# Four affine passes and two roundings of the context path handed from VectorE to ScalarE in a fused transformer kernel

## The chip, the cores and the metric

The kernel runs on one NeuronCore of a Trainium2 chip. The metric is the device time of one execution in microseconds (us). Engines are named as in the profile: PE (TensorE), ACT (ScalarE), DVE (VectorE), POOL (GpSimd), SP (the queue that issues most DMAs).

## The reference, cut to what matters

Two sequences of 512 tokens with 128 channels (`x`) pass four residual blocks, and two contexts of 154 rows with 96 channels (`ctx_768`) feed the first and the third. Before each block the tokens are normalised (layernorm).

```python
x = x + L0_xattn(layernorm(x), ctx_768, ...)   # 16-head attention over the context
x = x + L0_ffn(layernorm(x), ...)              # silu(x Wg) * (x Wu), then Wd; hidden width 384
x = x + L1_xattn(layernorm(x), ctx_768, ...)   # quantised linears, two attention layers, quantised MLP
x = x + L1_ffn(layernorm(x), ...)              # 16-expert weighted q, k, v, causal attention, experts again
```

The change lies in the context side of `L1_xattn`, whose linears are

```python
def bitnet_linear(x, W, b):
    w_scale = max(mean(abs(W)), 1e-5)
    qW = sign(W) * (abs(W) > 0.5 * w_scale)            # ternary weights
    i_scale = max(max(abs(x)), 1e-8) / 127.0           # one number over all of x
    qx = clip(round(x / i_scale), -128, 127)
    return einsum('...i,oi->...o', qx, qW) * (w_scale * i_scale) + b

vis = bitnet_linear(ctx, W_d2v, b_d2v)
image_embeds = bitnet_linear(vis, W_img, b_img)
kv_l = bitnet_linear(image_embeds, W_att_l, b_att_l)   # l = 0, 1
```

So each of three linears in a row needs the largest magnitude of its whole input before it can round it.

## The kernel before, in words

Everything is resident in SBUF, tokens are cut into 8 tiles of 128 (`NT`), 4 to a sequence (`TB`), and PSUM is used as 8 banks of 512 floats. Each engine has its own instruction list, written out by hand in program order in a block of its own (`sp`, `pool`, `act`, `pe`, `v`); the lists meet only in semaphores. An engine never passes over a waiting instruction, so the order of each list is part of the design. SP's queue issues all loads but those of the quantised weights at the start and then waits for results; nothing in it is touched.

The stretch of the change is the second block (the gated MLP, L0_ffn), two sequences with three hidden chunks each, six chunks n = 0 to 5:

- PE (`ffn_step(b, t)`, L947): step 0 turns the normalised tokens of sequence b; steps 1 to 3 make gate and up of one chunk (4 matmul records) and raise `gate`; step 4 makes the down projection (24 matmuls, L955) and raises `ffn`. The order is (0,1), then eight steps (0,2) (0,3) (1,0) (1,1) (0,4) (1,2) (1,3) (1,4), and after each of the eight comes `context_step(2)` to `context_step(9)`. Of these 2, 5 and 8 are the matmuls of the three linears (L899, L900; raising `bn0`, `bn1`, `bn_kv`), 3 and 6 spread the per-partition maxima over all partitions (L891, raising `mxb`, after waiting for `amax`), and 9 turns the keys (waits for `ka`).
- ACT (L588 to L595): for each chunk it waits for `gate`, makes the silu (L592, raising `silu`), and then rounds one expert's weights to the short format (`weight_high`, L565, raising `w_hi`). At n = 2 it also copies the turned tokens of sequence 1 (`take_tokens`, L582). After the loop come `take_tokens(3, 0, 4)` and eight more `weight_high`.
- POOL: `weight_low(e)` (L410) subtracts the rounded weights from the full ones, after `w_hi`; four of them, the reciprocal root for the third layernorm of sequence 0 (L358, L359), two more, and the same root for sequence 1.
- DVE: silu times up (`ffn_step`, L1389, raising `hid`), the residual add (L1393) with the statistics of the next layernorm (L1185, L1188), the ternary weights in pieces of 256 columns (`ternary`, L1325 and L1326), and between them the context path (`context_step`):
  - t = 2: output scale `osc[0]` (L1352), affine pass PSUM to `VIS` (L1354), its maxima (L1355);
  - t = 4: `step_size(1)` (L1340, L1342, L1343: largest, step, reciprocal), rounding to `QV` (`quantise`, L1348), output scale (L1359);
  - t = 5: affine pass to `IMG` (L1362), maxima (L1363), means (L1364, L1365);
  - t = 7: `step_size(2)`, rounding to `QI` (L1348), two output scales (L1370);
  - t = 8: two affine passes to `KA` (L1374).

All six passes are 128 partitions by 308 columns of float32. `link(...)` means that DVE waits for that instruction's own end before the next one starts.

After this stretch the third block begins with the maximum over all tokens, so it is one chain over both sequences; the fourth block is a long run of matmuls (L1128 to L1130) whose first results wait for the expert weights of all tokens.

Of the kernel before, what the change touches and what calls it, by code (L numbers as in the profile page):

```python
# [21 lines left out]
def build(nc, x, ctx_kv, Wq, bq, Wk, bk, Wv, bv, Wo, bo, w_gate, w_up, w_down,  # L22
# [29 lines left out]
    with ExitStack() as stack:  # L52
# [15 lines left out]
        def S(name):  # L68
            if name not in sems:
                sems[name] = stack.enter_context(nc.semaphore(name))  # L70
            return sems[name]
# [3 lines left out]
        def bank(k, n=512, off=0, rows=R):  # L75
            return PS[0:rows, k, off:off + n]
# [394 lines left out]
        def _(act):  # L471
# [89 lines left out]
            def weight_high(e):  # L561
                if e == 0:
                    act.wait_ge(S("ld_we"), 16 * 12)
                    act.wait_ge(S("pv"), NI)
                act.activation(WEh[:, e, :, :], WE[:, e, :, :], ACT.Copy).then_inc(S("w_hi"), 1)  # L565
# [14 lines left out]
            def take_tokens(stage, b, k):  # L580
                act.wait_ge(S(f"ln{stage}_T"), b + 1)
                act.activation(XNT[:, b * T:(b + 1) * T], bank(k), ACT.Copy).then_inc(S(f"ln{stage}_XT"), 1)  # L582
# [2 lines left out]
            take_heads(1)  # L585


            for n in range(B * HC):  # L588
                act.wait_ge(S("gate"), n + 1)
                if n >= 2:  # L590
                    act.wait_ge(S("hid"), n - 1)
                act.activation(SG[:, n % 2, :], bank(2 * (n % 2)), ACT.Silu).then_inc(S("silu"), 1)  # L592
                if n == HC - 1:
                    take_tokens(2, 1, 4)
                weight_high(n)  # L595
            take_tokens(3, 0, 4)
            for e in range(6, 14):
# [567 lines left out]
        def _(v):  # L1165
            chain = [0]

            def link(ins):

                chain[0] += 1  # L1170
                ins.then_inc(S("v_chain"), 1)
                v.wait_ge(S("v_chain"), chain[0])
# [176 lines left out]

            def context_step(t):  # L1350
                if t == 2:
                    link(v.tensor_tensor(osc[:, 0:1], isc[:, 0:1], wsc[:, 0:1], ALU.mult))  # L1352
                    v.wait_ge(S("bn0"), 1)
                    link(v.tensor_scalar(VIS[:, :], bank(7, NC), osc[:, 0:1], cols[:, 2:3], ALU.mult, ALU.add))  # L1354
                    v.tensor_reduce(amax[:, 1:2], VIS[:, :], AX.X, ALU.max, apply_absolute_value=True).then_inc(S("amax"), 1)  # L1355
                if t == 4:
                    step_size(1)
                    quantise(QV[:, :], VIS[:, :], 1, S("qx1"))
                    link(v.tensor_tensor(osc[:, 1:2], isc[:, 1:2], wsc[:, 1:2], ALU.mult))  # L1359
                if t == 5:  # L1360
                    v.wait_ge(S("bn1"), 1)
                    link(v.tensor_scalar(IMG[:, :], bank(7, NC), osc[:, 1:2], cols[:, 3:4], ALU.mult, ALU.add))  # L1362
                    v.tensor_reduce(amax[:, 2:3], IMG[:, :], AX.X, ALU.max, apply_absolute_value=True).then_inc(S("amax"), 1)  # L1363
                    link(v.tensor_reduce(avg[:, :], IMG[:, :].rearrange("p (b k) -> p b k", b=B), AX.X, ALU.add))  # L1364
                    link(v.tensor_scalar(avg[:, :], avg[:, :], 1.0 / NK, None, ALU.mult))  # L1365
                if t == 7:
                    step_size(2)
                    quantise(QI[:, :], IMG[:, :], 2, S("qx2"))
                    for l in range(2):
                        link(v.tensor_tensor(osc[:, 3 + l:4 + l], isc[:, 2:3], wsc[:, 3 + l:4 + l], ALU.mult))  # L1370
                if t == 8:
                    for l in range(2):
                        v.wait_ge(S("bn_kv"), l + 1)
                        v.tensor_scalar(KA[l][:, :, :].rearrange("p b k -> p (b k)"), bank(7 - l, NC), osc[:, 3 + l:4 + l],  # L1374
                                        cols[:, 5 + l:6 + l], ALU.mult, ALU.add).then_inc(S("ka"), 1)

            def ffn_weights():
                v.wait_ge(S("ld_ffn"), 48)
# [21 lines left out]
            for k in range(NI):  # L1400
                row_max(k, 0)
                row_max(k, 1)
                row_max(k, 2)
                if k == 1:
                    step_size(0)
                if k in (3, 5):
                    normalise((k - 3) // 2)
                if k == 4:
                    mean_magnitudes()
                if k == 7:  # L1410
                    add_residual(0)
                row_max(k, 3)
                split_maxima(k)
                if k == 0:
                    context_largest()
                if k == 3:
                    quantise(QC[:, :], cT, 0, S("qx0"))
                if k == 5:
                    for c in range(3):
                        ternary(c)  # L1420
                if k == 6:
                    for c in range(3, 5):
                        ternary(c)
# [16 lines left out]
            context_step(4)  # L1440
            context_step(5)
            ffn_step(0, 4)
            context_step(6)
            ternary(7)
            ffn_step(1, 1)
            context_step(7)
# [1 line left out]
            ffn_step(1, 2)  # L1448
            ternary(9)
            ffn_step(1, 3)  # L1450
            context_step(8)
            ternary(10)
            for i in range(TB):
                ln_norm(3, i)
# [207 lines left out]
```

## Time and profile before

| | us |
|---|---|
| median of 3 runs | 307.52 |
| lowest, highest | 306.49, 308.5 |
| the profiled execution, its own time | 307.57 |
| its span in the trace | 305.8 |
| mean granted TensorE clock | 0.95 of full speed |

The profiled execution's own time is 1.77 us more than its span: that lies around the first and the last recorded instruction. Times in rows are microseconds from the start of the span; in a row of a timeline the first number is the start, the second the time covered by the merged instructions, and the bracket is how long the engine had been idle and what released it. The engines' totals of a page are averages over stages with different limits.

### The profile page before, as it was taken

The page shows a single profiled execution, that of the slowest core. Times are in us where ns is not written, and L with a number is a line of the kernel's source. Part 1 is how long each engine was busy: PE and PEld are TensorE (multiplying, and loading weights), DVE is VectorE, ACT ScalarE, POOL GpSimd, SP SyncE. Part 2 cuts the span into 40 slices and gives each one's busy share as a digit, 9 for nine tenths or more (in the row PEclk, how much of TensorE's full clock was granted, in tenths as well). Part 3 has the DMA queues.
Part 4 walks back from the last instruction along what each step waited for, and adds up shares of the span by engine and source line. Part 5 has one row for each costly group of instructions (what it writes and reads, how often), then busy time and mean ns, then how long its engine had stood idle before and what let it go on. Part 6 is the DMA issues. An engine that isn't in the chain of part 4 may idle for free.

```text
span 305.8 us, 4134 instructions
## 1 busy us (share of the span) xinstructions
PE 251.3 (82%) x1250; PEld 176.4 (58%) x1250; DVE 224.6 (73%) x593; ACT 153.8 (50%) x390; POOL 162.6 (53%) x205
## 2 busy tenths in 40 slices
PE   1649799989869758779887997699999999979981
PEld 0526565555434527566445775486787868757750
DVE  7595677798536799684569878558667776878796
ACT  4125576556653323851528215265656565665761
POOL 5561078744674241493303454676667666663773
PEclk9995699999998999999999979899999999997997
DMA  6599100000000000000000000000000000000000
GB/s 197 107 291 290 29 4 0 0 2 0 1 0 2 0 0 0 2 1 1 2 0 0 2 0 2 0 0 1 0 2 2 0 0 3 0 0 17 20 17 18
DMA packets 16183, 7.76 MB, mean 25 GB/s; under 512 B 3041, under 2 KB 16033, under 8 KB 16161
## 3 DMA queue, kind: packets, MB, share of 16 engines
q1 hardware_dynamic: 14737, 6.40, 8.4%
q10 hardware_dynamic: 1424, 1.10, 1.2%
q8 instruction: 10, 0.16, 0.2%
q14 instruction: 12, 0.10, 0.1%
HBM read 6.97 MB, written 0.52 MB: 25 GB/s over the span
## 4 chain that ended last, share of the span: by engine, by line
PE 45%; DVE 32%; POOL 9%; ACT 6%; issue 4%; DMA 2%; SPq 1%; DVEq 0%; POOLq 0%; ACTq 0%
PE PS L1128 6%; PE PS L1129 6%; PE PS L1130 6%; PE PS L705 4%; POOL PT L396 4%; DVE ACO L1595 4%; PE PS L831 2%; PE PS L784 2%; POOL ACP L453 2%; PE PS L1153 2%; PE PS L817 2%; DVE ACD L1592 2%; DVE hmx L1517 2%; DMA rows_b<-in_L_xattn_bv 2%; DVE mx L1281 2%
## 5 line engine op out<-in xcount | busy, mean ns | idle before, releaser
L453 POOL TENSOR_TENSOR ACP<-ACP,YS 128x384 f32<-128x384 f32 x48 | 48.5, 1011 | 17.2 <-ACT YS L671 14.7
L671 ACT ACTIVATE YS<-PS,RW 128x384 f32<-128x384 f32 (+2 forms) x96 | 39.9, 472 | 29.9 <-PE PS L1130 24.8
L1592 DVE SCALAR_TENSOR_TENSOR ACD<-PS,RW,ACD 128x128 f32<-128x128 f32 (+2 forms) x88 | 41.4, 471 | 9.3 <-PE PS L1130 6.8
L1128 PE MATMUL PS<-WEh,XTh 128*128 128x512 f32 x96 | 42.7, 444 | 2.6 <-ACT YS L671 2.0
L396 POOL TENSOR_SCALAR PT<-PT 128x512 f32<-128x512 f32 x40 | 25.2, 630 | 28.8 <-ACT PT L540 26.8
L1129 PE MATMUL PS<-WEl,XTh 128*128 128x512 f32 x96 | 39.1, 408 | 0.0
L1130 PE MATMUL PS<-WEh,XTl 128*128 128x512 f32 x96 | 38.9, 406 | 0.0
L1281 DVE TENSOR_REDUCE mx<-PS 128x4 f32<-128x616 f32 x32 | 24.6, 793 | 11.3 <-PE PS L784 11.0
L540 ACT ACTIVATE PT<-PS 128x512 f32<-128x512 f32 x40 | 22.4, 597 | 10.2 <-PE PS L817 9.5
L1128 PEld LDWEIGHTS PS<-WEh,XTh 128*128 128x128 f32 x96 | 18.9, 197 | 7.1 <-ACT YS L671 2.4
L671 ACT ACTIVATE YS<-PS,RWO 128x128 f32<-128x128 f32 x64 | 18.3, 368 | 7.6 <-PE PS L1130 7.5
L1130 PEld LDWEIGHTS PS<-WEh,XTl 128*128 128x128 f32 x96 | 18.8, 196 | 4.7
L1595 DVE SCALAR_TENSOR_TENSOR ACO<-PS,RWO,ACO 128x128 f32<-128x128 f32 x56 | 19.7, 351 | 2.2 <-PE PS L1130 0.3
L1129 PEld LDWEIGHTS PS<-WEl,XTh 128*128 128x128 f32 x96 | 18.9, 196 | 3.8 <-issue 0.2
L410 POOL TENSOR_TENSOR WEl<-WE,WEh 128x384 fp32r<-128x384 f32 x16 | 16.8, 1072 | 7.8 <-ACT WEh L565 7.7
L784 PE MATMUL PS<-KBD,QS 96*128 96x308 f32 x64 | 19.1, 391 | 2.3 <-DVE mx L1281 1.6
L784 PEld LDWEIGHTS PS<-KBD,QS 96*128 96x128 f32 x64 | 12.5, 216 | 7.9 <-issue 3.7
L426 POOL TENSOR_TENSOR OEl<-OE,OEh 128x512 fp32r<-128x512 f32 x4 | 5.0, 1266 | 22.0 <-ACT OEh L570 22.0
L453 POOL TENSOR_TENSOR ACP<-YS 128x384 f32<-128x384 f32 x8 | 8.1, 1012 | 15.6 <-ACT YS L671 7.5
L464 POOL TENSOR_TENSOR PO<-YS 128x512 f32<-128x512 f32 x8 | 10.4, 1298 | 11.0 <-ACT YS L671 10.8
L1128 PE MATMUL PS<-OEh,AOh 128*128 128x512 f32 x32 | 14.8, 461 | 1.6 <-DVE ACO L1595 1.6
L1023 PE MATMUL PS<-ident 128*128 128x128 f32 x126 | 16.0, 278 | 0.0
(292 smaller groups left out, 574.1 us busy)
## 6 DMA issues: line engine op xcount, KB each, us to landing
WE<-in_L_ffn_q_proj SPq DMA_DIRECT2D x4, 256.0 KB, 4.8
WE<-in_L_ffn_k_proj SPq DMA_DIRECT2D x4, 256.0 KB, 4.9
WE<-in_L_ffn_v_proj SPq DMA_DIRECT2D x4, 256.0 KB, 4.8
OE<-in_L_ffn_o_proj SPq DMA_DIRECT2D x4, 256.0 KB, 4.9
X<-in_x SPq DMA_DIRECT2D x2, 256.0 KB, 3.1
WL<-in_L_xattn_W_f ACTq DMA_DIRECT2D x1, 512.0 KB, 4.9
out<-X SPq DMA_DIRECT2D x8, 64.0 KB, 1.5
WL<-in_L_xattn_W_f ACTq DMA_DIRECT2D x1, 256.0 KB, 5.1
```

What stands on the lines that cost most here:

```text
L396: pool.tensor_scalar(PT0[:, v % NP, :], PT0[:, v % NP, :], 1.0, FLOOR, ALU.min, ALU.max).then_inc(S("bounded"), 1)
L410: pool.tensor_tensor(WEl[:, e, :, :], WE[:, e, :, :], WEh[:, e, :, :].bitcast(F32), ALU.subtract).then_inc(S("w_lo"), 1)
L453: added = pool.tensor_tensor(acc, first, part(e), ALU.add)
L540: act.activation(PT0[:, v % NP, :], bank(4 + v % 2), ACT.Exp).then_inc(S("probs"), 1)
L671: last = act.activation(YS[:, slot, base + off:base + off + z - a], bank(2 + n % RING, z - a, off), ACT.Copy, scale=w[:, t, e:e + 1])
L784: last = pe.matmul(bank(2 * (n % 2) + a, 2 * NK), QS[0:3 * KP, g, q0:q0 + R], KBD[0:3 * KP, b, g, 2 * a:2 * a + 2, :].rearrange("p h k -> ...
L1128: pe.matmul(bank(k), xh, wh, start=True, stop=False)
L1129: pe.matmul(bank(k), xh, wl, start=False, stop=False)
L1130: pe.matmul(bank(k), xl, wh, start=False, stop=True).then_inc(S("product"), 1)
L1281: v.tensor_reduce(mx[:, k % 2, i, :].rearrange("p (a h) -> p a h", a=2), PS[:, 2 * (n % 2):2 * (n % 2) + 2, 0:2 * NK].rearrange("p a (h k) ...
L1592: ins = v.scalar_tensor_tensor(acc, src, w, acc, ALU.mult, ALU.add)
L1595: ins = v.scalar_tensor_tensor(ACO[:, :], src, RWO[:, t, e:e + 1], prev, ALU.mult, ALU.add)
```

## The change

The four affine passes become ScalarE activations (`Identity`, with a per-partition scale and a per-partition bias), and the two roundings become ScalarE activations (`Copy`, with a per-partition scale and a constant bias). They stand in ScalarE's list between a silu and the `weight_high` of the same n. VectorE keeps maxima, means, step sizes and output scales, and raises a new semaphore `osc` for the scales; ScalarE raises the new `vis` and `img`. The first output scale is made early, in round k = 4 of the first attention. The calls `context_step(6)` and `context_step(8)`, which have become or were empty, go.

```diff
+            def take_linear(j, dst, k, bias, ready, done):
+                act.wait_ge(S("osc"), (1, 2, None, 3, 4)[j])
+                act.wait_ge(ready[0], ready[1])
+                act.activation(dst, bank(k, NC), ACT.Identity, bias=cols[:, bias:bias + 1], scale=osc[:, j:j + 1]).then_inc(done, 1)
+
+            def context_step(n):
+                if n == 1:
+                    take_linear(0, VIS[:, :], 7, 2, (S("bn0"), 1), S("vis"))
+                if n == 2:
+                    act.wait_ge(S("sc"), 2)
+                    act.wait_ge(S("vis"), 1)
+                    act.activation(QV[:, :], VIS[:, :], ACT.Copy, scale=rinv[:, 1:2], bias=MAGIC).then_inc(S("qx1"), 1)
+                if n == 3:
+                    take_linear(1, IMG[:, :], 7, 3, (S("bn1"), 1), S("img"))
+                if n == 4:
+                    act.wait_ge(S("sc"), 3)
+                    act.wait_ge(S("img"), 1)
+                    act.activation(QI[:, :], IMG[:, :], ACT.Copy, scale=rinv[:, 2:3], bias=MAGIC).then_inc(S("qx2"), 1)
+                if n == 5:
+                    for l in range(2):
+                        take_linear(3 + l, KA[l][:, :, :].rearrange("p b k -> p (b k)"), 7 - l, 5 + l, (S("bn_kv"), l + 1), S("ka"))
+
             for n in range(B * HC):
...
                 act.activation(SG[:, n % 2, :], bank(2 * (n % 2)), ACT.Silu).then_inc(S("silu"), 1)
                 if n == HC - 1:
                     take_tokens(2, 1, 4)
+                context_step(n)
                 weight_high(n)
...
             def context_step(t):
                 if t == 2:
-                    link(v.tensor_tensor(osc[:, 0:1], isc[:, 0:1], wsc[:, 0:1], ALU.mult))
-                    v.wait_ge(S("bn0"), 1)
-                    link(v.tensor_scalar(VIS[:, :], bank(7, NC), osc[:, 0:1], cols[:, 2:3], ALU.mult, ALU.add))
+                    v.wait_ge(S("vis"), 1)
                     v.tensor_reduce(amax[:, 1:2], VIS[:, :], AX.X, ALU.max, apply_absolute_value=True).then_inc(S("amax"), 1)
                 if t == 4:
                     step_size(1)
-                    quantise(QV[:, :], VIS[:, :], 1, S("qx1"))
-                    link(v.tensor_tensor(osc[:, 1:2], isc[:, 1:2], wsc[:, 1:2], ALU.mult))
+                    v.tensor_tensor(osc[:, 1:2], isc[:, 1:2], wsc[:, 1:2], ALU.mult).then_inc(S("osc"), 1)
                 if t == 5:
-                    v.wait_ge(S("bn1"), 1)
-                    link(v.tensor_scalar(IMG[:, :], bank(7, NC), osc[:, 1:2], cols[:, 3:4], ALU.mult, ALU.add))
+                    v.wait_ge(S("img"), 1)
                     v.tensor_reduce(amax[:, 2:3], IMG[:, :], AX.X, ALU.max, apply_absolute_value=True).then_inc(S("amax"), 1)
...
                 if t == 7:
                     step_size(2)
-                    quantise(QI[:, :], IMG[:, :], 2, S("qx2"))
                     for l in range(2):
-                        link(v.tensor_tensor(osc[:, 3 + l:4 + l], isc[:, 2:3], wsc[:, 3 + l:4 + l], ALU.mult))
-                if t == 8:
-                    for l in range(2):
-                        v.wait_ge(S("bn_kv"), l + 1)
-                        v.tensor_scalar(KA[l][:, :, :].rearrange("p b k -> p (b k)"), bank(7 - l, NC), osc[:, 3 + l:4 + l],
-                                        cols[:, 5 + l:6 + l], ALU.mult, ALU.add).then_inc(S("ka"), 1)
+                        v.tensor_tensor(osc[:, 3 + l:4 + l], isc[:, 2:3], wsc[:, 3 + l:4 + l], ALU.mult).then_inc(S("osc"), 1)
...
                 if k == 0:
                     context_largest()
+                if k == 4:
+                    v.tensor_tensor(osc[:, 0:1], isc[:, 0:1], wsc[:, 0:1], ALU.mult).then_inc(S("osc"), 1)
...
             ffn_step(0, 4)
-            context_step(6)
             ternary(7)
...
             ffn_step(1, 3)
-            context_step(8)
             ternary(10)
```

## Rows read from the trace of the kernel before

**Rows 1.** Page: busy time, share of the span and instructions of each engine.
```profile
PE 251.3 (82%) x1250; PEld 176.4 (58%) x1250; DVE 224.6 (73%) x593; ACT 153.8 (50%) x390; POOL 162.6 (53%) x205
```
**Rows 2.** Chain that ended last, 88 to 127 us: start, us, what.
```profile
99.08 0.30 DVE osc L1352
...
102.17 1.98 PE PS L947 x4
...
104.42 2.69 PE PS L955 x24
...
107.21 0.70 DVE X L1393
...
115.99 1.02 DVE KA L1374 x2
...
119.66 0.61 DVE X L1393
```
**Rows 3.** Busy time by stretch, all engines, 104 to 121 us.
```profile
104.00:121.00 17.00, 12.43 (x83) 9.38 (x83) 14.90 (x42) 4.50 (x10) 4.54 (x5) 1.00 0.00 0
```
**Rows 4.** Timeline of VectorE: the six passes, the output scales, what follows them.
```profile
99.40 0.60 DVE L1354 TENSOR_SCALAR VIS<-PS,osc,cols 128x308 f32<-128x308 f32 x1
100.03 0.47 DVE L1355 TENSOR_REDUCE amax<-VIS 128x1 f32<-128x308 f32 x1
...
103.54 0.38 DVE L1348 TENSOR_SCALAR QV<-VIS,rinv 128x308 f32<-128x308 f32 x1
...
111.32 0.66 DVE L1348 TENSOR_SCALAR QI<-IMG,rinv 128x308 f32<-128x308 f32 x1
111.90 0.34 DVE L1370 TENSOR_TENSOR osc<-isc,wsc 128x1 f32<-128x1 f32 x2
...
113.79 0.35 DVE L1325 TENSOR_SCALAR WLt<-WL,wth 128x256 f16<-128x256 f32 x1
114.17 1.09 DVE L1326 SCALAR_TENSOR_TENSOR WQb<-WL,wth,WLt 128x256 f16<-128x256 f32 x1
```
**Rows 5.** Timeline of ScalarE, the silus of chunks 1 and 5.
```profile
97.26 0.60 ACT L592 ACTIVATE SG<-PS 128x512 f32<-128x512 f32 x1 [0.71 <-PE PS L947]
97.75 0.52 ACT L565 ACTIVATE WEh<-WE 128x384 fp32r<-128x384 f32 x1
...
112.77 0.60 ACT L592 ACTIVATE SG<-PS 128x512 f32<-128x512 f32 x1 [2.68 <-PE PS L947]
```
**Rows 6.** Timeline of GpSimd, the subtractions of experts 1, 4 and 5.
```profile
98.35 0.99 POOL L410 TENSOR_TENSOR WEl<-WE,WEh 128x384 fp32r<-128x384 f32 x1 [0.72 <-ACT WEh L565]
...
110.81 0.99 POOL L410 TENSOR_TENSOR WEl<-WE,WEh 128x384 fp32r<-128x384 f32 x1
113.86 1.13 POOL L410 TENSOR_TENSOR WEl<-WE,WEh 128x384 fp32r<-128x384 f32 x1 [2.06 <-ACT WEh L565]
```
**Rows 7.** ScalarE by line and shape: count, busy us, mean ns, idle before.
```profile
L540 ACT ACTIVATE PT<-PS 128x512 f32<-128x512 f32 x40 | 22.4, 597 | 10.2 <-PE PS L817 9.5
...
L633 ACT ACTIVATE HT<-PS,f1b,osc 128x512 f32<-128x512 f32 x8 | 5.5, 788 | 8.0 <-DVE f1b L1512 8.0
...
L641 ACT ACTIVATE HT<-HT,rinv 128x512 f32<-128x512 f32 x4 | 2.6, 710 | 1.2 <-DVE rinv L1343 1.2
...
L507 ACT ACTIVATE KS<-PS 96x308 fp32r<-96x308 f32 x4 | 1.4, 424 | 1.8 <-PE PS L744 1.8
...
L592 ACT ACT_TABLE_LOAD x1 | 1.3, 1283 | 0.0
```
**Rows 8.** TensorE by stretch in the last block: us, busy, clock, DMA.
```profile
188.00:192.00 4.00, 4.00 (x19) 1.00 0.02 4
192.00:196.50 4.50, 2.02 (x9) 1.00 0.00 0
196.50:200.00 3.50, 3.41 (x10) 0.54 0.00 0
```
**Rows 9.** Timeline of TensorE, the first product that waited for its bank to be emptied.
```profile
186.76 0.50 PE L1128 MATMUL PS<-WEh,XTh 128*128 128x512 f32 x1 [1.98 <-ACT YS L671]
```

## The prediction

> **What bounds the kernel now.** I read the page's totals first, then the chain of waits, then the lists of the three engines that the change touches. The totals name no single bound: TensorE is busy 82% of the span, VectorE 73%, ScalarE 50% [rows 1]. Those are averages over four blocks, so the stretch itself decides. The chain between 99 and 120 us runs through two engines: VectorE up to the end of the first maxima, then TensorE (ScalarE's copy of the turned tokens, four gate and up matmuls from 102.17, the down projection of sequence 0 from 104.42), and from the residual add at 107.21 VectorE alone until the second residual add at 119.66 [rows 2]. The stretch from 104 to 121 shows the same by load: of 17.0 us VectorE works 14.9, TensorE 12.4, ScalarE 4.5 [rows 3]. What comes after the second residual add (statistics, normalisation, one maximum over all tokens) hangs on it, so what that add gains, the kernel gains, unless a later stretch gives it back. I judge the change by this one start, 119.6 us in the trace of before.
>
> **What is taken off VectorE.** Two halves, before and after the first residual add.
>
> First half, to 107.2. Chunk 1's product ends at 99.08. Behind it stand 0.30 us of output scale on the chain [rows 2], then the affine pass at 99.40, and the maxima start at 100.03 [rows 4]. The scale moves to the first attention, where it is one instruction of 0.15 to 0.17 (the later ones: two in 0.34 [rows 4]); I cost it at nothing, since VectorE waits for scores there in each round, and at 0.2 us if that idle time is gone. The affine pass goes to ScalarE, which starts chunk 1's silu at 97.26 and its weight rounding 0.49 later, at 97.75 [rows 5]: the pass can start at 97.75 in the rounding's place. So the maxima can follow chunk 1's product without a gap, at 99.0 where it was 100.03: 1.03 us earlier. The turned tokens of sequence 1 stand behind these maxima in TensorE's list, so the gate matmuls at 102.17 come 1.03 earlier too, if nothing else holds them.
>
> Second half, from 107.2 to 119.6, on a VectorE that never waits in it: rounding to QI goes, start 111.32 to next start 111.90, 0.58; the two scales no longer wait for their own end, about 0.1 of 0.34; the two passes to KA go, 1.02 [rows 2, 4]. That is 1.70 us. In all 2.73 before what is added.
>
> **What ScalarE pays.** It has no row with 308 columns and pointer operands, so I bound it from the nearest. A plain copy out of PSUM takes 0.597 us for 512 columns and 0.424 for 308 [rows 7], 0.173 less for 204 columns fewer. With pointer scale and pointer bias 512 columns take 0.788, so 308 take 0.615; with pointer scale alone 0.710, so 308 take 0.54 [rows 7]. Bounds: 0.42 (the plain 308) and 0.79 (the full 512). I take 0.62 for the affine passes and 0.54 for the roundings: four times 0.62 and twice 0.54 are 3.6 us, on an engine that is busy 4.5 of 17.0 us [rows 3]. Most of it is beside other work:
> - VIS, 97.75 to 98.37, ends before chunk 1's product on VectorE does. Nothing.
> - QV waits for the step size, and is itself waited for by the second linear (TensorE), behind it by the down projection of sequence 0, and in ScalarE's list by the weight rounding and chunk 3's silu. It takes 0.54 where VectorE took 0.38 [rows 4]. It ends at about the time when chunk 3's gate matmuls do, so up to 0.2 us shows.
> - IMG ends some 0.6 us behind the second linear. VectorE waits for it, but then has nothing urgent until the down projection is done, nearly 3 us. Nothing; its cover is that projection (2.69 us in the chain [rows 2]).
> - QI waits for the second step size, and behind it stand the rounding of expert 4 and chunk 5's silu. QI ends near 111.1; chunk 5's silu would start near 112, when its matmuls are done (112.77 before [rows 5]). Nothing; if QI came a microsecond later, it would cost that.
> - The two KA passes stand behind the last silu and are read by TensorE (the turn of the keys) only after the second down projection. Nothing, but the rounding of expert 5 stands behind them.
>
> **What is moved onto GpSimd, and back to VectorE.** The weight roundings of experts 1, 2, 4 and 5 come later, and with them the subtractions on GpSimd. The trace shows that these hold up certain VectorE instructions: the ternary piece at 114.17 took 1.09 us and ended at 115.26, and the subtraction that began at 113.86 ended at 114.99; QI ran from 111.32 to 111.98, and the subtraction from 110.81 ended at 111.80 [rows 4, 6]. The scale at 99.08 also ended just after the subtraction of 98.35 (+0.99) did [rows 2, 6]. Products with one operand in PSUM show none of this. So I placed the subtractions anew (each starts 0.07 behind the end of its rounding):
> - expert 1: rounding 98.27 to 98.79, subtraction 98.86 to 99.86. VectorE's first ternary instruction (start 99.39 now, 0.35 long) is held to about 100.0, 0.28 us lost. Chunk 2's product, the step size, QV and the second linear follow: QV then runs from about 102.8 to 103.3, the second linear starts near 103.4, the down projection 0.76 us earlier than before, and the first residual add is at 106.45 instead of 107.21. Of 1.03 remain 0.76; the 0.2 of QV lies inside this.
> - expert 4: rounding behind QI, 111.05 to 111.57; subtraction 111.64 to 112.64. The ternary instruction behind chunk 4's product, due at 112.28, is held to about 112.8: 0.16 more than its own 0.35.
> - expert 5: silu near 112.0, KA to 113.6, rounding 113.5 to 114.0; subtraction 114.1 to 115.1. The last ternary piece, due near 114.3, is held as the row of 1.09 was, ending near 115.4. Before, one such piece was held too, so this is no loss against before, only no gain.
>
> **The sum.** 0.76 + 1.70 - 0.16 = 2.30 us earlier at the second residual add: 117.3. TensorE's second down projection, 24 matmuls of 2.69 in the chain for the first one, begins at the last product, about 114.0 where it was 115.99, and is done near 116.9, so VectorE is last by 0.4 us. The profiled execution took 307.57, its span 305.8 and 1.77 around it. 307.57 - 2.30 = 305.3, which is 2.2 below the median of the runs (307.52), 0.7%. **305.3 us.**
>
> The Trainium skill, in "ScalarE: Activation LUTs", section "Rules for kernel authors", advises against this kind of move: adds and multiplies belong on VectorE. By that rule alone the kernel would gain nothing or lose. The rows bear out half of it, since 308 columns are no faster on ScalarE (0.62 worked out, 0.60 on VectorE), and the other half depends on which engine is full here.
>
> **The rivals.**
> 1. The forecast, 305.3; chance 0.50. Its own range is 304.5 to 306.3.
> 2. The subtractions miss VectorE's sensitive instructions. Then 0.28 and 0.16 come back, and the last product ends near 113.4. TensorE's down projection would end at 116.5 and becomes the last releaser: 119.6 - 116.5 = 3.1, 304.5 us. For it: a shift of 0.3 us of one start is enough. Against it: VectorE has few gaps, so a subtraction of 1 us nearly always meets something. Chance 0.20.
> 3. The round trips eat the first half. QV's wait, then the rounding of expert 2, then chunk 3's silu and IMG stand in one list; should the hand-offs cost 0.2 more each than the 0.02 to 0.04 between pieces of the chain, four of them take the 0.76, and 1.5 remain at most; with one more held ternary piece (0.7, as the row of 1.09 against 0.35 to 0.48) 0.8 remains: 306.3 to 306.8. Chance 0.19.
> 4. The changed function needs another activation table. A load takes 1.28 us [rows 7]. The trace has no `Identity`, but it has `Copy` between silus, and `Relu` between exponentials, with no load between them. If it did: loads ahead of VIS, of chunk 2's silu, of IMG, of chunk 4's silu and of KA. The maxima would then start at about 99.7, chunk 2's silu at 101.3 and IMG near 106.8, and the first residual add would stand behind the means at 108.6, 1.4 later than before; with 1.7 gained after it 307.3. Chance 0.04. By the Trainium skill, same page, section "Table sets: the hidden batching unit", identity, relu and copy come with every set; by it the loads are none.
> 5. Slower than before: the clock. Behind the idle end of the stretch 192 to 196.5 (2.0 of 4.5 us busy) the granted clock is 0.54 from 196.5 to 200, ten records in 3.5 us where the full clock makes 19 in 4 [rows 8], so nearly the lower of the two levels, 1.2 of 2.4 GHz. After another idle time of 2.0 us, before 186.76, the clock was 1.00 [rows 8, 9]. Ten records at the full clock take 2.1 us and not 3.5, so such a stretch costs about 1.5 us where TensorE is the chain. A last block moved 2.3 us earlier can meet one more or one less. From the second additional one on the kernel is slower: 305.3 + 3.0 = 308.3. For it: idle times of like length had both outcomes. Against it: one fewer is as likely. Chance 0.07, like accidents that I can't name included; one more such stretch alone gives 306.8 and lies in the range.
>
> **How the numbers follow.** 1% of 307.5 is 3.1 us, about what a measurement of this kernel can tell from no change. Faster by over 1% means below 304.4: half of rival 2 (0.10), one in six of the forecast's own case through a stretch of low clock that goes (0.09) and a little of rival 3's opposite, 0.03: 0.22. Slower by over 1% means above 310.6, which rival 5 reaches only with more than it has been priced at, and rival 4 if a switch costs more than the row: 0.05. The rest, 0.73, is within 1%. The range reaches from rival 2 with a clock stretch less (303.4) to no change (307.4): 303.4 to 307.4.
>
> **What would show each step.** Right: the maxima of VIS start within 0.1 us of chunk 1's product's end; ScalarE's six activations near 0.62 and 0.54 with no table load between 91 and 117 us; VectorE idle some 1.5 us before the maxima of IMG; first residual add at 106.4 to 106.5, the second near 117.3, with VectorE and not TensorE as the last before it; one or two ternary instructions over 0.45 (L1325) or 0.6 us (L1326) while a subtraction runs. Wrong: a chain that passes through ScalarE's QV, IMG or QI; a first residual add after 107; silus of chunks 3 or 5 that start later than before; a later stretch that is longer than before by more than 0.3 us although its rows are the same.

## The result and the profile after

| | before | after |
|---|---|---|
| median, us | 307.84 (6 runs) | 302.30 (6 runs) |
| lowest to highest | 306.49 to 309.23 | 301.25 to 302.94 |
| the profiled execution, its span | 307.57, 305.8 | 301.25, 299.5 |
| mean granted TensorE clock of it | 0.950 | 0.963 |

The ratio is 0.9841 with a 95% interval of 0.9801 to 0.988: the kernel became 4.9 us faster by the ratio and 5.5 by the medians, where 2.3 had been forecast. 302.3 lies below the stated range of 303.4 to 307.4.

The chain that ended last, 86 to 125 us, of the kernel after (start, us, what); it answers to [rows 2]:

```profile
97.18 0.59 DVE HH L1403
97.77 0.38 DVE amax L1377
98.15 0.54 DVE WLt L1349
...
101.46 0.56 ACT QV L600
...
102.51 2.69 PE PS L979 x24
...
105.29 0.70 DVE X L1407
...
115.43 0.69 DVE xmx L1470
116.11 0.61 DVE X L1407
```

The maxima now follow chunk 1's product at once. The chain runs over ScalarE's QV, which the prediction had named as a sign of being wrong, then over the first down projection, and is VectorE alone from the first residual add to the second, as before. The whole piece starts 1.3 us earlier than in the profile before (chunk 1's product at 97.09 in VectorE's list, 98.40 before), although nothing ahead of it had changed but one small instruction. So only differences inside it may be read as the change's.

The timeline of ScalarE after, 88 to 122 us:

```profile
95.96 0.60 ACT L615 ACTIVATE SG<-PS 128x512 f32<-128x512 f32 x1 [0.71 <-PE PS L971]
96.45 0.60 ACT L592 ACTIVATE VIS<-PS,cols,osc 128x308 f32<-128x308 f32 x1
...
101.46 0.55 ACT L600 ACTIVATE QV<-VIS,rinv 128x308 f32<-128x308 f32 x1 [1.69 <-DVE rinv L1367]
...
102.81 0.60 ACT L592 ACTIVATE IMG<-PS,cols,osc 128x308 f32<-128x308 f32 x1
...
109.41 0.56 ACT L606 ACTIVATE QI<-IMG,rinv 128x308 f32<-128x308 f32 x1 [1.65 <-DVE rinv L1367]
...
111.35 1.10 ACT L592 ACTIVATE KA<-PS,cols,osc 128x308 f32<-128x308 f32 x2
```

0.60 and 0.55 us stand where 0.62 and 0.54 had been worked out, and no table load between them: `Identity` runs beside the silu. That is what the Trainium skill states in "ScalarE: Activation LUTs", section "Table sets: the hidden batching unit" (identity, copy and relu come with every set); the trace agrees. TensorE, timeline after, behind QV:

```profile
102.06 0.30 PE L923 MATMUL PS<-unshift,WQTs 128*128 128x308 f16 x1 [0.26 <-ACT QV L600]
```

TensorE waits 0.26 us for QV. Before, it did not wait there: its second linear started at 103.99, 0.45 us after QV had started on VectorE (103.54, [rows 4]). Now 0.60 us lie between the two starts, so QV on ScalarE costs the path 0.15 us. VectorE and GpSimd, timelines after, where the subtractions meet the ternary pieces (compare [rows 4, 6]):

```profile
98.08 0.61 DVE L1349 TENSOR_SCALAR WLt<-WL,wth 128x256 f16<-128x256 f32 x1
...
111.06 0.54 DVE L1349 TENSOR_SCALAR WLt<-WL,wth 128x256 f16<-128x256 f32 x1
...
113.14 1.10 DVE L1350 SCALAR_TENSOR_TENSOR WQb<-WL,wth,WLt 128x256 f16<-128x256 f32 x1
```

```profile
97.54 0.99 POOL L410 TENSOR_TENSOR WEl<-WE,WEh 128x384 fp32r<-128x384 f32 x1 [1.22 <-ACT WEh L565]
...
110.45 1.00 POOL L410 TENSOR_TENSOR WEl<-WE,WEh 128x384 fp32r<-128x384 f32 x1 [1.52 <-ACT WEh L565]
112.94 1.02 POOL L410 TENSOR_TENSOR WEl<-WE,WEh 128x384 fp32r<-128x384 f32 x1 [1.49 <-ACT WEh L565]
```

Each long ternary instruction ends just behind a subtraction. Now the last block, TensorE by stretch, after, around the same two idle times that stood ahead of low clock in the kernel before (compare [rows 8]):

```profile
192.00:194.00 2.00, 0.94 (x5) 1.00 0.00 0
194.00:198.00 4.00, 4.00 (x19) 1.00 0.00 0
268.00:272.00 4.00, 2.20 (x9) 1.00 0.06 16
272.00:276.00 4.00, 3.79 (x19) 1.00 0.06 16
```

Full clock at both. The idle times themselves are as long in both kernels, in the timeline of TensorE before and after:

```profile
196.59 0.58 PE L705 MATMUL PS<-ident,QKVN 128*128 128x128 f32 x2 [2.58 <-DVE QKVN L1608]
...
274.90 1.70 PE L1153 MATMUL PS<-qkT 128*128 128x512 f32 x2 [1.81 <-DVE AOl L1633]
```

```profile
193.06 0.44 PE L729 MATMUL PS<-ident,QKVN 128*128 128x128 f32 x2 [2.58 <-DVE QKVN L1622]
...
269.88 1.10 PE L1177 MATMUL PS<-qkT 128*128 128x512 f32 x2 [1.80 <-DVE AOl L1647]
```

To see where the 6.3 us between the two spans lie, the starts of VectorE's instructions are subtracted along the program. The three that bound the second block's pieces, before and after:

```profile
98.40 0.67 DVE L1389 TENSOR_TENSOR HH<-SG,PS 128x512 f32<-128x512 f32 x1
...
107.21 0.69 DVE L1393 TENSOR_TENSOR X<-X,PS 128x512 f32<-128x512 f32 x1 [0.90 <-PE PS L955]
...
119.58 0.68 DVE L1393 TENSOR_TENSOR X<-X,PS 128x512 f32<-128x512 f32 x1
```

```profile
97.09 0.68 DVE L1403 TENSOR_TENSOR HH<-SG,PS 128x512 f32<-128x512 f32 x1
...
105.29 0.69 DVE L1407 TENSOR_TENSOR X<-X,PS 128x512 f32<-128x512 f32 x1 [0.38 <-PE PS L979]
...
116.03 0.68 DVE L1407 TENSOR_TENSOR X<-X,PS 128x512 f32<-128x512 f32 x1
```

Each row of the table is one piece of the program:

| piece, us | before | after | gain |
|---|---|---|---|
| start to chunk 1's product | 98.40 | 97.09 | 1.31 |
| to the first residual add | 8.81 | 8.20 | 0.61 |
| to the second residual add | 12.37 | 10.74 | 1.63 |
| to the expert weights of the tokens | 65.90 | 65.90 | 0.00 |
| to the sum of the last tile's q, k, v | 84.09 | 82.61 | 1.48 |
| to the end of VectorE's work | 34.30 | 33.01 | 1.29 |

2.24 us are local. The 4.1 others are in pieces whose code is the same, and in those the granted clock differs: 0.61 and 0.53 for 32 to 40 us before, 0.89 and 0.68 after; 0.54 from 196.5 before, 1.00 after; 0.67 for 276 to 280 before, 1.00 after. One profile of each can't say whether that is chance. But all 6 runs of after lie below all 6 of before by 3.5 us or more, so most of the gain recurs.

The theory to be tested: the change is worth its local 2.25 us, and the rest is granted clock, which depends on TensorE's idle times. Rivals: the rest has another cause that lasts with a held clock; or the clock depends on where in time the last block falls.

### The profile page after: what moved, and what is told of

It reads as the page before. It is cut to its first block, busy times and chain, and to the rows that moved or that the text cites. A ratio compares the mean times of both kernels' runs of the same rounds, so it can differ in the third digit from the quotient of the medians.

```text
span 299.5 us, 4138 instructions
## 1 busy us (share of the span) xinstructions
PE 246.5 (82%) x1250; PEld 172.9 (58%) x1250; DVE 221.8 (74%) x587; ACT 156.3 (52%) x396; POOL 162.6 (54%) x205
## 4 chain that ended last, share of the span: by engine, by line
PE 41%; DVE 34%; POOL 9%; ACT 7%; issue 4%; DMA 2%; SPq 1%; DVEq 0%; POOLq 0%; ACTq 0%
PE PS L1152 5%; PE PS L1153 5%; PE PS L1154 5%; DVE ACO L1609 4%; PE PS L729 4%; POOL PT L396 4%; PE PS L855 2%; POOL ACP L453 2%; PE PS L841 2%; PE PS L808 2%; ACT YS L695 2%; DVE ACD L1606 2%; DVE hmx L1531 2%; DVE mx L1305 2%; PE PS L1177 2%
## 5 line engine op out<-in xcount | busy, mean ns | idle before, releaser
L1152 PE MATMUL PS<-WEh,XTh 128*128 128x512 f32 x96 | 42.1, 438 | 2.7 <-ACT YS L695 2.0
L1153 PE MATMUL PS<-WEl,XTh 128*128 128x512 f32 x96 | 38.4, 400 | 0.0
L1154 PE MATMUL PS<-WEh,XTl 128*128 128x512 f32 x96 | 38.3, 399 | 0.0
L1047 PEld LDWEIGHTS PS<-ident 128*128 128x128 f32 x126 | 15.0, 192 | 1.0 <-issue 0.8
```

What stands on the lines that cost most here:

```text
L1047: pe.matmul(bank(k, R), ident[:, :], ident[:, :], start=True, stop=True)
L1152: pe.matmul(bank(k), xh, wh, start=True, stop=False)
L1153: pe.matmul(bank(k), xh, wl, start=False, stop=False)
L1154: pe.matmul(bank(k), xl, wh, start=False, stop=True).then_inc(S("product"), 1)
```

## The experiments

`hold_clock(k, n)` is the kernel's own helper: n small matmuls into bank k whose results nobody reads. "Piece 1" is chunk 1's product to first residual add, "piece 2" from there to the second one, by starts on VectorE. Ratios are to the kernel before, run on the same chip. Where the distance of two kernels is the difference of two ratios, its "give or take" is an estimate from their two intervals.

**The two idle times of the last block filled.** Into the kernel before (`e1`) and the one after (`e2`):

```diff
                 t = attention_at(n, 4)
                 if t is not None:
+                    if t == 0:
+                        hold_clock(0, 9)
                     pe.wait_ge(S("qkvn"), t + 1)
...
                     pe.wait_ge(S("qkT"), t + 1)
+                    if t == NT - 1:
+                        hold_clock(0, 6)
```

> The kernel before, with 9 extra small matmuls of TensorE in its idle 2.6 us ahead of the first turned q and k of the last block (196.6 us in its trace) and 6 in the idle 1.8 us ahead of the last attention tile (274.9). Theory (clock): the two stretches at a granted clock of 0.54 and 0.67 behind these idle times, which the trace of after does not have, are what took the kernel before 2.8 us longer there; with the idle filled they go: 307.8 - 2.8 = 305.0, ratio 0.990 to 0.993, and the last block without low clock after 185 us. Rival (execution to execution chance in the one profile, the 3 us have another cause): no change, 307.5 to 308.2.

> The changed kernel with the same extra matmuls in the same two places. Theory (clock): it has no low stretch there to lose, so 302.3 stays within 0.5, ratio to before 0.982 to 0.985, and the distance to the kernel before with the same filling is the local gain alone, 2.2 to 2.8 us. Rival: the same distance as without filling, 5.5 us.

Measured: before, filled, 306.99 (12 runs, 304.17 to 308.44), ratio 0.9957 (0.9925 to 0.9989); after, filled, 301.74, ratio 0.9787 (0.9745 to 0.9828). The low clock in the last block is gone in the first (1.00 in every four microseconds from 188 to 296), and its last two pieces take 82.6 and 33.05 us as in the profile after. Yet the time falls by 1.3 us (by the ratio) and not by 2.8, and the distance between the two kernels is 5.2 us, give or take 1.6, where it was 4.9 without filling. Both theories' figures missed, and for the distance the rival's came out. So the last block's stretches can't be the whole. The profile of `e1` shows another part, TensorE by stretch, in the second block:

```profile
94.00:104.00 10.00, 6.95 (x17) 0.76 0.00 0
104.00:110.00 6.00, 6.00 (x33) 0.84 0.00 0
```

Pieces 1 and 2 took 23.9 us here, 21.2 in the first profile of the same code. In that block the change itself shortens TensorE's idle times: the wait for the last product ahead of the second down projection is 2.9 us before and 1.6 after, the one for the first maxima 1.3 and 0.3.

**One half of the change at a time.** `e4` leaves QI and KA on VectorE, `e9` leaves VIS, QV and IMG there. Both cuts are against the kernel after:

```diff
e4:
-                if n == 4:
-                    act.wait_ge(S("sc"), 3)
...
                     step_size(2)
+                    quantise(QI[:, :], IMG[:, :], 2, S("qx2"))
...
e9:
-                if n == 1:
-                    take_linear(0, VIS[:, :], 7, 2, (S("bn0"), 1), S("vis"))
...
+                    link(v.tensor_scalar(VIS[:, :], bank(7, NC), osc[:, 0:1], cols[:, 2:3], ALU.mult, ALU.add))
```

> The changed kernel with the rounding to QI and the two passes to KA back on VectorE, as before; VIS, QV and IMG stay on ScalarE. By the sum of the prediction the first half gives 0.76 us at the first residual add and the second half 1.54 at the second one: locally 1.5 us slower than after, 303.8, if the clock grants are those of after; up to 306.6 if the last block's low stretches come back. Rival (the second half gave nothing because TensorE's down projection ends last): 302.3 to 302.6.

> The other half alone: VIS, QV and IMG back on VectorE, QI and the two passes to KA on ScalarE. Theory (the halves add): from the start of chunk 1's product to the first residual add 8.8 us as before, from there to the second one 10.7 us as in the changed kernel, 12.4 before; together 19.5 where no low clock falls in. Median between before and after, 303.5 to 306. Rival (the second half only pays because the first has freed TensorE earlier): 12.0 or more between the two adds.

Measured: `e4` 306.22, ratio 0.994 (0.9908 to 0.9972); `e9` 305.19, ratio 0.9962 (0.993 to 0.9993). Piece 1 is 7.92 in `e4` and 8.81 in `e9`, piece 2 is 13.51 and 10.73. The timeline of VectorE in `e9` has the two residual adds that bound piece 2:

```profile
106.81 0.69 DVE L1402 TENSOR_TENSOR X<-X,PS 128x512 f32<-128x512 f32 x1 [0.90 <-PE PS L970]
...
117.54 0.68 DVE L1402 TENSOR_TENSOR X<-X,PS 128x512 f32<-128x512 f32 x1
```

So the second half is worth 1.64 us without the first, and its rival falls. `e4`'s piece 2 holds a stretch of low clock (113 to 117 us) and can't be compared; the low stretches of the last block, which had been allowed for, are not in its profile (82.69 and 33.03 us for the last two pieces). In total the halves hardly add: 0.0060 and 0.0038 make 0.0098, both together gave 0.0159, and the difference is only just outside what the intervals allow. The mean clock over all runs of each goes with that: 0.955 in `e4` and 0.953 in `e9`, as in the kernel before (0.952 and 0.956 in the two sets of its runs beside them), and 0.960 in the kernel after.

**Five idle times filled.** The last block's two and three of the second block (`e5` before, `e6` after with 1, 6 and 5 instead of 5, 6 and 10):

```diff
+                if t == 3:
+                    hold_clock(4, 5)
                 if t in (3, 6):
                     spread_rows(t // 3)
...
+                    if n == 5:
+                        hold_clock(4, 6)
                     if n >= 2:
                         pe.wait_ge(S("hid"), n - 1)
...
+                    if b:
+                        hold_clock(4, 10)
                     pe.wait_ge(S("hid"), (b + 1) * HC)
```

> The kernel before with TensorE's idle times filled by extra small matmuls in the two places of the last block and in three of the second block: 5 ahead of the spread of VIS's maxima, 6 ahead of the last gate and up matmuls, 10 ahead of the second down projection. Theory (stretches of low granted clock make up what the changed kernel gained beyond the local 2.25 us, and TensorE's idle times bring them): faster than the kernel with the two last places filled alone (307.0), 304.8 to 306.0, mean clock above its 0.957. Rival (the fills cost or do nothing in the second block): 307.0 or more.

> The changed kernel filled in the same five places (1, 6 and 5 in the second block, where its idle times are shorter). Theory: it has fewer low stretches to lose, 301.0 to 301.8, and stands 2.3 to 3.8 us below the kernel before with the same filling. Rival (the gain beyond 2.25 us is no matter of the clock): it stands 5.5 us below it.

Measured: before, filled, 303.68, ratio 0.9879 (0.985 to 0.9909), below what was expected; after, filled, 301.83, ratio 0.9806 (0.9766 to 0.9846). The distance between the kernels is 0.0073, or 2.2 us, give or take 1.5, just under the 2.3 to 3.8 expected, where it was 5.2 with the last block alone. Filling the second block thus took 0.0078 (2.4 us) more off the kernel before, and nothing off the one after. The fills don't hide a cost in the kernel after: in the profile of `e6` pieces 1 and 2 take 18.92 us and the three behind them 65.93, 82.68 and 33.04, as without fills. In `e5` they take 20.95, 65.88, 82.61 and 33.03. Behind the second residual add the two filled kernels are alike within 0.1 us, and pieces 1 and 2 differ by 2.03. So the gain beyond the local one, some 3 of the 5 us (give or take 2), goes away when TensorE's idle times are filled, above all those of the second block.

**Both kernels again, a second profile each.**

> The kernel before unchanged, for a second profile of it. Theory: the stretches of low clock lie in other places than in the first profile, the second block lasts 21.2 us from the start of chunk 1's product to the start of the second residual add where none falls into it, 1.3 to 1.5 us more per stretch that does. Rival (low clock is fixed to places of the program): the same places, 32 to 40, 91 to 95, 196 to 201, 275 to 279 us.

> The changed kernel unchanged, for a second profile. Theory: the same stretch lasts 18.9 us without low clock, 2.25 less than before, whatever the total; fewer stretches of low clock than in the kernel before between 95 and 290 us. Rival: the 18.9 of the first profile was luck, and it varies by a microsecond without a low clock in it.

Measured: 307.99 and 301.32. Neither the theory nor the rival on the places holds alone: in the kernel before, low clock came again at 33 to 40, 91 to 95 and 275 to 279 us, it was gone at 196, and two stretches are new. The first of these, TensorE by stretch:

```profile
96.00:101.00 5.00, 3.50 (x14) 1.00 0.00 0
101.00:106.00 5.00, 4.47 (x13) 0.66 0.00 0
106.00:112.00 6.00, 4.30 (x26) 1.00 0.00 0
```

101 to 106 is where its gate matmuls and its first down projection stand; the other new stretch lies at 118 to 122. Pieces 1 and 2 took 23.61, which is 2.4 more than in the first profile for two such stretches, a little under the 1.3 to 1.5 each that had been expected. The kernel after repeated itself: 18.93 us for pieces 1 and 2 (18.94 the first time), full clock from 95 to 172 and from 190 to 292. The start to chunk 1's product took 97.77 and 97.20 us, 0.57 apart, so most of the 1.31 us of the table did not recur.

**The subtractions of experts 1 to 5 out of the second block.**

```diff
-            for e in range(4):
-                weight_low(e)
-            ln_batch(3, 0)
-            for e in range(4, 6):
-                weight_low(e)
-            ln_batch(3, 1)
+            weight_low(0)
+            ln_batch(3, 0)
+            ln_batch(3, 1)
...
-            for e in range(6, E):
+            for e in range(1, E):
                 weight_low(e)
```

> The changed kernel with GpSimd's subtractions of experts 1 to 5 moved behind its addition for the fourth residual, out of the second block. Theory (they hold up VectorE's ternary instructions, as L1349 at 98.08 with 0.61, L1349 at 111.06 with 0.54 and L1350 at 113.14 with 1.10 us): these take 0.35, 0.35 and 0.48, the last product comes 0.4 us earlier, and TensorE's down projection then ends last, so chunk 1's product to second residual add takes 18.3 to 18.5 us instead of 18.9. In total 0.3 to 0.5 less, or nothing, since the five subtractions then meet VectorE in the third block. Rival (the long ternary instructions have another cause): 18.9 and the same long ones.

Measured: 303.45, ratio 0.9872 (0.9833 to 0.991), where 0.3 to 0.5 us less than the kernel after, or nothing, had been expected. VectorE's timeline:

```profile
112.63 0.35 DVE L1346 TENSOR_SCALAR WLt<-WL,wth 128x256 f16<-128x256 f32 x1
113.02 0.49 DVE L1347 SCALAR_TENSOR_TENSOR WQb<-WL,wth,WLt 128x256 f16<-128x256 f32 x1
...
115.81 0.69 DVE L1404 TENSOR_TENSOR X<-X,PS 128x512 f32<-128x512 f32 x1 [0.44 <-PE PS L976]
```

The ternary instructions are short again (0.35 and 0.49 for 0.35 and 1.10), and TensorE's down projection is now last before the second residual add, which waits 0.44 us for it: 18.37 us for pieces 1 and 2, as expected. This is the prediction's rival 2, made to happen: 2.81 us less than the 21.18 of the kernel before, where the rival had 3.1. By the Trainium skill, "SBUF — State Buffer", section "SBUF: two separate sides", one pair of ports is shared by GpSimd and certain VectorE operations (those in a two-port mode, or with two inputs in SBUF), and whichever starts first holds it for its whole instruction while the other is blocked. The trace agrees in the main: in the profile after, the instruction that began at 113.14 ended at 114.24, behind the subtraction from 112.94 to 113.96; but only 0.28 behind it, less than the 0.49 that it takes when nothing holds it. In total the move did not pay. Its profile has low clock at 194 to 199 us again, and from the second residual add to the expert weights of the tokens it takes 66.9 us instead of 65.9; with one profile it isn't settled which of the two recurs.

**A delay with TensorE kept busy.**

```diff
+            for _ in range(3):
+                link(v.tensor_reduce(avga[:, 0:1], XN[:, 0:TB, :]...))
             ffn_step(1, 4)
...
+            hold_clock(3, 8)
             pe.wait_ge(S("x2"), B)
```

> The changed kernel with three extra 512-column maxima on VectorE (2.1 us, results unused) ahead of the second residual add, and 8 extra small matmuls on TensorE meanwhile, so that everything behind comes 1.3 to 2.1 us later without more idle time. Theory A (idle TensorE brings the low clock, not the place): 302.2 + 1.3 to 2.1 = 303.5 to 304.3. Theory B (the place of the last block in time decides): its low stretches come back, 305 to 307.

Measured: 305.17, ratio 0.9916 (0.9887 to 0.9946), on a chip where the kernel before took 306.92. By the ratios that is 0.0075 or 2.3 us over the kernel after. Piece 2 took 12.89 us instead of 10.74, a delay of 2.15. The last block kept its clock:

```profile
190.00:292.00 102.00, 94.62 (x431) 1.00 0.01 4
```

The time doesn't decide: the median lies in B's range, 302.2 and the 2.3 of the ratio make 304.5, just above A's, and the interval is 303.4 to 305.3 at this chip's level. The profile speaks for A in the last block. It has one low stretch elsewhere, at 134 to 138, and the piece around it took 67.60 us instead of 65.90. The same piece takes 67.45 to 67.58 in `e1`, `e4` and `e13`, so such a stretch comes and goes without the delay too.

**The start filled too.** `e12` is the kernel after with the five fills and these, `e13` the kernel before with the same:

```diff
+            pe.wait_ge(S("k_stack"), 1)
+            hold_clock(0, 14)
             pe.wait_ge(S("q"), B)
...
                     pe.wait_ge(S("qs"), B * NG)
+                    hold_clock(6, 2)
+                if k == 1:
+                    hold_clock(6, 2)
...
+                if k == 1:
+                    hold_clock(6, 2)
                 if k >= 1:
                     turn_maxima(k - 1)
```

> The changed kernel with the fills of the second and the last block, and the start of the first attention filled as well: 14 extra small matmuls in TensorE's idle 4.1 us at 18.5, and three times 2 in its idle 0.7 us around 30 to 34. Theory (low clock between 21 and 40 us stands behind idle time too, and costs both kernels alike): one or two of the three stretches there go, 1.3 to 2.8 us: 299.0 to 300.5, below both kernels. Rival (the start's low clock has another cause, or the fills delay what they precede): 301.5 or more.

> The kernel before with all the fills of the changed kernel's best version (start of the first attention, second block, last block). Theory: with the low clock mostly gone from both, the change is worth its local 2.25 us and no more: ratio 0.9774 + 0.0073 = 0.985, 302.5 to 303.2 where before is 307.3; mean clock 0.975 or more. Rival (the change gives something beyond the local gain that is no matter of the clock): 305 or more, ratio over 0.991.

Measured: `e12` 300.50, ratio 0.9774 (0.9734 to 0.9814), the fastest of all; `e13`, on another chip where the kernel before took 308.17, 303.51, ratio 0.9859 (0.9806 to 0.9912); mean clock of their runs 0.979 and 0.977. TensorE by stretch at the start of `e12`:

```profile
16.00:24.00 8.00, 7.01 (x41) 1.00 1.07 290
24.00:32.00 8.00, 6.27 (x30) 1.00 1.14 282
32.00:40.00 8.00, 7.66 (x45) 1.00 0.04 11
```

against the same stretch of the kernel before:

```profile
20.00:32.00 12.00, 8.43 (x24) 0.72 1.10 275
32.00:42.00 10.00, 8.62 (x34) 0.66 0.02 4
```

The kernel after, unfilled, has 0.72 and 0.83 there. All the low clock at the start is gone in `e12`. In `e13` the fills took away the stretch between 22 and 29 us, but one between 31 and 35 is left:

```profile
32.00:40.00 8.00, 7.99 (x43) 0.83 0.03 10
```

With the mean clock nearly the same in both kernels, the change is worth 0.0085, or 2.6 us, give or take 2. In the two profiles pieces 1 and 2 take 21.19 and 18.95 us, the local 2.24 again.

Over all profiles: with the last block's idle times filled, none of 6 has low clock between 188 and 292 us; without, 4 of 8 have it (`e9` and `e10` and both of the kernel before), although these idle times are as long in both kernels. In the second block, without its fills, the kernel before has low clock in 2 of 3 profiles, and the kernel after in none of 3.

## Why the prediction was wrong

The local mechanism was right, and its sum came out: 2.30 us worked out, 2.24 measured, which is closer than its two halves were, as their errors cancel. One term of the total had been set at nothing.

- **VectorE's first half** (0.76 predicted): 0.61. The maxima came 1.03 us earlier, as worked out. The held ternary instruction cost 0.26 (0.61 us instead of 0.35), 0.28 had been worked out. QV's 0.15 came on top, where the text had put up to 0.2 inside the 0.76, though 1.03 - 0.28 left no room for it. A chain through QV was named there as a sign of being wrong, and it came; a cost of up to 0.2 for QV had been named too. Whether the instruction is held at all depends on a little: in `e2`, where TensorE had full clock from 88 to 96 us, the subtraction was over in time, and piece 1 took 7.93, as it did in `e4` and `e11` (7.92) with full clock there.
- **The second half** (1.54): 1.63; alone, in `e9`, 1.64. The held instructions were predicted one by one, and came: 0.54 for 0.35 at expert 4's subtraction, 1.10 at expert 5's. The two output scales, no longer waiting for their own end, gave 0.24 (0.14 to the next start instead of 0.38) where 0.1 had been put.
- **ScalarE's price** (0.62 and 0.54 each, all beside other work but up to 0.2): 0.60 and 0.55; VectorE waited 1.82 for IMG, and had nothing else to do until the down projection was done.
- **VectorE and not TensorE last at the second residual add**: so it was, by some 0.1 us and not 0.4 (the down projection's last matmul ends at 115.91, the add starts at 116.03). That the subtractions made it so, `e10` shows.
- **Table loads**: none.
- **Where it failed: the clock.** The prediction knew the low stretches and their price (about 1.5 us, 1.48 and 1.29 measured in the last block), but set them to zero in the sum, with the reason that a last block moved as a whole "can meet one more or one less" and "one fewer is as likely". That is the step that fell. Filling the idle times shows it: with the second and the last block filled in both kernels, the kernel before gained 3.7 us by its ratio and the one after 1.1, and of 4.9 us between them 2.2 remained; with the start filled as well, 2.6. So the clock's term was some 2.3 to 2.7 us by the ratios, give or take 2, of one sign, and about as large as the local gain. In the second block the likely way is that the change shortens TensorE's idle times (2.9 to 1.6 us, 1.3 to 0.3), and no low stretch was seen there after it. In the last block the idle times are as long as before, and why fewer of them were followed by low clock isn't shown. The range failed with the term: its lower end allowed for one stretch less and nothing below.
- **The rival that the clock makes it slower** had the right cause with the wrong sign.

Open: why neither half alone gets much of the clock's term. Their mean clocks say that they don't; in which idle time the decision falls wasn't tried one by one. And how far the place in time matters beside the idle times (`e11`) is not settled, for the last block above all.

## What to carry to other kernels

Where the profile shows stretches of low granted clock behind idle times of TensorE, a change that shortens TensorE's waits can be worth its local gain and some of those stretches, as here. So give the clock a term of its own in the sum and let the range hold more than one stretch on either side, and take two profiles of the same kernel before calling a stretch fixed. Compare two kernels piece by piece between the same instructions, since pieces with equal code show what isn't the change's. Filling TensorE's idle times with unread matmuls in both kernels separates the two, and here it was also worth some 2 us by itself (302.3 to 300.5, or 0.0067 by the ratios).

## What the runs showed that had not been expected

A fill of 14 + 6 small matmuls ahead of and in the first attention brought the granted clock of the kernel after from 0.72 and 0.83 (20 to 42 us) to 1.00, and took one of the two low stretches there from the kernel before. And two unchanged profiles of the kernel before had some low stretches in the same places and others in different ones, while two of the kernel after agreed within 0.02 us from chunk 1's product to the second residual add.
